# Window attention: values held as TensorE weights, probabilities streamed, output transposed

## The edit

The values become the stationary operand (32 columns for two heads: `HV = 2 * HD`, eight values, the ones column and seven zeros for each head), and the transposed probabilities are streamed, 64 columns for a window. The output comes out with channels on partitions and tokens along the free axis, so it needs no transpose. The sums now lie on one partition of each head's 16, so four new matmuls (`pe_sums`) bring them back to tokens on partitions, VectorE takes the reciprocal there, ScalarE repeats each 16 times (`act_wide`), four matmuls against the identity (`pe_shares`) turn that to the output's layout, and VectorE multiplies (`dve_ot`). ScalarE copies the undivided output out of PSUM first (`act_raw`). `w_proj` is laid out in the same 16-row steps, its bias on the row that holds the ratio 1. The last four pieces of the diff are the lists of TensorE, ScalarE and VectorE: `pe_shares` stands where `pe_proj` stood, and `pe_proj` comes after `pe_pv` of pair 2.

```diff
@@ -26,7 +26,7 @@
 UNCUT = B * (NW - 1)
 
 KEYS = NH * N
-HV = HD + 1
+HV = 2 * HD
 F = 4 * C
 EPS = 1e-5
 PIX = 16
...
@@ -162,8 +162,10 @@
         probs = sb("probs", [P, 2, NH, HALF])
         probs_t = sb("probs_t", [P, 2, NH // 2, P])
         row_max = sb("row_max", [P, 2, NH])
-        rec = sb("rec", [P, PAIRS * NH])
-        oa = sb("oa", [P, PAIRS, C])
+        pick = sb("pick", [P, NH])
+        raw = sb("raw", [P, 512])
+        rec = sb("rec", [P, PAIRS, NH])
+        rec_wide = sb("rec_wide", [P, PAIRS, NH * HV])
         ot = sb("ot", [P, 512])
         x1 = sb("x1", [P, 2, PAIRS, C])
         x1b = sb("x1b", [P, 2, PAIRS, C])
...
@@ -224,8 +227,9 @@
                     sp.dma_start(out, in_).then_inc(loaded, 16)
                 sp.wait_ge(zeroed, 3)
                 load(w_qkv[0:C, :], V["qkv_t"][k])
-                load(w_proj[0:C, :], V["proj_t"][k])
-                load(w_proj[C:C + 1, :], V["proj_b"][k:k + 1, :])
+                for h in range(NH):
+                    load(w_proj[h * HV:h * HV + HD, :], V["proj_t"][k, h * HD:h * HD + HD])
+                load(w_proj[HD:HD + 1, :], V["proj_b"][k:k + 1, :])
                 load(w_up[0:C, :], V["w1_t"][k])
                 load(w_down[:, :, :], V["w2_t"][k].rearrange("(f p) c -> p f c", p=P))
                 load(b_down[:, :], V["b2"][k:k + 1, :].broadcast_to([P, C]))
...
@@ -290,7 +297,7 @@
                 nc.vector.memset(v_blk[HALF:P, :, :, :, :], 0.0).then_inc(prep, 1)
                 nc.vector.memset(probs[:, :, :, :], 0.0)
                 nc.vector.memset(xa[:, :, :, :], 0.0)
-                for t in (xt, ot, xt2):
+                for t in (xt, xt2):
                     nc.vector.memset(t[C:P, :], 1.0)
                 if k == 0:
                     nc.vector.memset(patches[:, :, :, :], 0.0).then_inc(prep, 1)
...
@@ -455,6 +462,8 @@
             g = group.g
             pe.wait_ge(exp_ready, g * 4 + (p + 1))
             after(pe, pt_ready, g * 4 + (p - 1))
+            if p == 2:
+                after(pe, rec_ready, g)
             for hp in range(NH // 2):
                 i = nc.tensor.transpose(ps_pt[p % 2][:, hp * P:(hp + 1) * P],
                                         probs[:, p % 2, 2 * hp:2 * hp + 2, :].rearrange("p a b -> p (a b)"), ident[:, :])
...
@@ -465,20 +474,33 @@
             pe.wait_ge(pt_ready, g * 4 + (p + 1))
             if p == 0:
                 pe.wait_ge(v_ready, g + 1)
-                after(pe, oa_ready, g)
+                after(pe, raw_ready, g)
             for half in range(2):
+                w = 2 * p + half
                 for hp in range(NH // 2):
-                    at = (p * 4 + hp) * 2 * HV
-                    i = nc.tensor.matmul(ps_o[HALF * half:HALF * half + HALF, at:at + 2 * HV],
-                                         probs_t[:, p % 2, hp, HALF * half:HALF * half + HALF],
-                                         v_blk[:, u, 2 * p + half, hp, :], start=True, stop=True)
+                    i = nc.tensor.matmul(ps_o[2 * HV * hp:2 * HV * hp + 2 * HV, w * HALF:w * HALF + HALF],
+                                         v_blk[:, u, w, hp, :],
+                                         probs_t[:, p % 2, hp, HALF * half:HALF * half + HALF], start=True, stop=True)
             i.then_inc(pv_done, 1)
 
-        def pe_ot(pe, group):
+        def pe_sums(pe, group):
             g = group.g
-            pe.wait_ge(oa_ready, g + 1)
+            pe.wait_ge(raw_ready, g + 1)
+            last = isinstance(g, int) and g + 1 == GROUPS
+            pe.wait_ge(pt_ready, GROUPS * 4 if last else (g + 1) * 4 + 1)
+            for p in range(PAIRS):
+                at = p * NH
+                i = nc.tensor.matmul(ps_pt0[:, at:at + NH], raw[:, p * P:(p + 1) * P], pick[:, :], start=True, stop=True)
+            i.then_inc(sums_psum, 1)
+
+        def pe_shares(pe, group):
+
+            g = group.g
+            pe.wait_ge(wide_ready, g + 1)
             after(pe, h_ready, g * 2)
-            pe_transpose(pe, ps_d, oa).then_inc(ot_psum, 1)
+            for p in range(PAIRS):
+                i = nc.tensor.matmul(ps_d[:, p * P:(p + 1) * P], rec_wide[:, p, :], ident[:, :], start=True, stop=True)
+            i.then_inc(share_psum, 1)
 
         def pe_proj(pe, group):
             g = group.g
...
@@ -531,11 +553,18 @@
             after(act, pv_done, g * 4 + (p - 1))
             nc.scalar.copy(probs_t[:, p % 2, :, :].rearrange("p a b -> p (a b)"), ps_pt[p % 2][:, :]).then_inc(pt_ready, 1)
 
-        def act_ot(act, group):
+        def act_raw(act, group):
             g = group.g
-            act.wait_ge(ot_psum, g + 1)
-            after(act, proj_psum, g)
-            nc.scalar.copy(ot[0:C, :], ps_d[0:C, :]).then_inc(ot_ready, 1)
+            act.wait_ge(pv_done, g * 4 + 4)
+            after(act, ot_ready, g)
+            nc.scalar.copy(raw[:, :], ps_o[:, :]).then_inc(raw_ready, 1)
+
+        def act_wide(act, group):
+            g = group.g
+            act.wait_ge(rec_ready, g + 1)
+            after(act, share_psum, g)
+            nc.scalar.copy(rec_wide[:, :, :].rearrange("p a (h d) -> p (a h) d", d=HV),
+                           rec[:, :, :].rearrange("p a h -> p (a h)").unsqueeze(2).broadcast_to([P, PAIRS * NH, HV])).then_inc(wide_ready, 1)
 
         def act_xt2(act, group):
             g = group.g
...
@@ -585,15 +614,17 @@
                 i = nc.vector.tensor_copy(blk[HALF:P, half, :, :, HV:HV + HD], rows[:, :, 1:NH:2, :])
             i.then_inc(v_ready, 1)
 
-        def dve_oa(dve, group):
+        def dve_rec(dve, group):
             g = group.g
-            dve.wait_ge(pv_done, g * 4 + 4)
-            o = ps_o[:, 0:PAIRS * NH * HV].rearrange("p (a v) -> p a v", v=HV)
-            nc.vector.reciprocal(rec[:, :].unsqueeze(2), o[:, :, HD:HV]).then_inc(rec_ready, 1)
-            dve.wait_ge(rec_ready, g + 1)
-            after(dve, ot_psum, g)
-            nc.vector.tensor_tensor(oa[:, :, :].rearrange("p a (h d) -> p (a h) d", d=HD), o[:, :, 0:HD],
-                                    rec[:, :].unsqueeze(2).broadcast_to([P, PAIRS * NH, HD]), ALU.mult).then_inc(oa_ready, 1)
+            dve.wait_ge(sums_psum, g + 1)
+            after(dve, wide_ready, g)
+            nc.vector.reciprocal(rec[:, :, :], ps_pt0[:, 0:PAIRS * NH].rearrange("p (a h) -> p a h", h=NH)).then_inc(rec_ready, 1)
+
+        def dve_ot(dve, group):
+            g = group.g
+            dve.wait_ge(share_psum, g + 1)
+            after(dve, proj_psum, g)
+            nc.vector.tensor_tensor(ot[:, :], raw[:, :], ps_d[:, :], ALU.mult).then_inc(ot_ready, 1)
 
         def dve_x1(dve, group):
             g, u = group.g, group.odd
...
@@ -747,6 +778,7 @@
                 def step(do):
                     do(pe_scores, 0, 2)
                     do(pe_up, -2)
+                    do(pe_sums, -1)
                     do(pe_qk, 1)
                     do(pe_probs_t, 0, 1)
                     do(pe_pv, 0, 0)
...
@@ -754,15 +786,15 @@
                     do(pe_scores, 0, 3)
                     do(pe_v, 1)
                     do(pe_probs_t, 0, 2)
-                    do(pe_ot, -1)
                     do(pe_pv, 0, 1)
 
                     do(pe_scores, 1, 0)
-                    do(pe_proj, -1)
+                    do(pe_shares, -1)
                     do(pe_probs_t, 0, 3)
                     if k == 0:
                         do(pe_patch, 3)
                     do(pe_pv, 0, 2)
+                    do(pe_proj, -1)
 
                     do(pe_scores, 1, 1)
                     do(pe_down, -2)
...
@@ -775,13 +807,14 @@
             @block.scalar
             def _(act):
                 def step(do):
+                    do(act_raw, -1)
                     do(act_gelu, -2)
                     do(act_qk, 1)
                     do(act_exp, 0, 2)
                     do(act_pt, 0, 1)
+                    do(act_wide, -1)
 
                     do(act_pt, 0, 2)
-                    do(act_ot, -1)
                     do(act_exp, 0, 3)
 
                     do(act_pt, 0, 3)
...
@@ -797,13 +830,14 @@
             def _(dve):
                 def step(do):
                     do(dve_shift, 0, 2)
-                    do(dve_oa, -1)
+                    do(dve_rec, -1)
                     if k == 0:
                         do(lambda dve, group: norm_apply(dve, "pe", group, affine=True), 2)
 
                     do(dve_shift, 0, 3)
                     do(dve_v, 1)
                     do(dve_ln1_stats, 2)
+                    do(dve_ot, -1)
 
                     do(dve_shift, 1, 0)
                     do(dve_x1, -1)
```

More of the change, by code:

```diff
@@ L193, in swin_block @@
         p_psum, pt_ready, pv_done = sem("p_psum"), sem("pt_ready"), sem("pv_done")
-        rec_ready, oa_ready, ot_psum, ot_ready = sem("rec_ready"), sem("oa_ready"), sem("ot_psum"), sem("ot_ready")
+        raw_ready, sums_psum, rec_ready, wide_ready = sem("raw_ready"), sem("sums_psum"), sem("rec_ready"), sem("wide_ready")
```

(16 more changed lines are left out.)

## The program it belongs to

```python
qkv = (xw @ p['qkv_w'].T + p['qkv_b']).reshape(B_, N, 3, NH, HD).transpose(2, 0, 3, 1, 4)
q, k, v = (qkv[0], qkv[1], qkv[2])
attn = jnp.einsum('bhnd,bhmd->bhnm', q * SCALE, k)
attn = attn + p['rpb'][rpi].transpose(2, 0, 1)[None]
...
attn = jax.nn.softmax(attn, axis=-1)
o = jnp.einsum('bhnm,bhmd->bhnd', attn, v).transpose(0, 2, 1, 3).reshape(B_, N, C)
o = o @ p['proj_w'].T + p['proj_b']
```

## The kernel as it stood

| | |
|---|---|
| median of 3 runs | 11017.24 us |
| the profiled execution | 11042.21 us, its span 11040.5 us |
| TensorE matmul busy, weight loads busy | 82%, 57% of the span |
| VectorE, ScalarE, GpSimd busy | 55%, 32%, 40% of the span |
| 200 to 2300 us (first Swin block) | TensorE 2004.31 us, VectorE 1741.81 us, ScalarE 1211.42 us, GpSimd 1256.41 us busy; granted clock 1.00 |
| 3000 to 4500 us (second Swin block) | TensorE 1342.71 us, VectorE 970.94 us, ScalarE 806.46 us, GpSimd 757.92 us busy; granted clock 0.93 |
| VectorE L572, subtract of 128x392 from PSUM | x1024, 568 ns each |

### One profiled run, no edit

How to read it: one execution, slowest core, us unless ns; L and a number is a source line. 1 busy time by engine, 2 the same in 40 slices (tenths; PEclk the granted TensorE clock), 3 DMA queues, 4 the chain that set the end, 5 groups by cost and what they waited for, 6 DMA issues and landing times. The chain is left out here.

```text
span 11040.5 us, 240540 instructions
## 1 busy us (share of the span) xinstructions
PE 9099.0 (82%) x81314; PEld 6248.1 (57%) x81314; DVE 6052.6 (55%) x17569; ACT 3577.4 (32%) x6611; POOL 4401.9 (40%) x7166
## 2 busy tenths in 40 slices
PE   7999999987888888885998899799799588999400
PEld 5666666664555555553665566566566366777300
DVE  7888888866666666664333333333333376444322
ACT  4555555544555555552111111111111121222100
POOL 4656555544555555552000110001100176555655
PEclk9999999998999999996999999999999787555555
DMA  0000000000000000000000000000000012445599
GB/s 7 13 12 13 12 12 12 11 15 10 15 15 15 15 15 15 15 15 13 2 2 2 2 2 2 3 2 2 3 2 2 15 48 40 36 35 35 48 49 58
DMA packets 428783, 176.43 MB, mean 16 GB/s; under 512 B 367831, under 2 KB 407451, under 8 KB 428315
## 3 DMA queue, kind: packets, MB, share of 16 engines
q0 software_dynamic: 28928, 29.68, 8.5%
q1 hardware_dynamic: 398716, 139.05, 5.1%
q10 hardware_dynamic: 672, 0.80, 0.0%
HBM read 100.33 MB, written 94.77 MB: 18 GB/s over the span
## 5 line engine op out<-in xcount | busy, mean ns | idle before, releaser
L644 POOL TENSOR_SCALAR k_rows<-kt,head_mask 64x196 f32<-64x196 f32 x3840 | 1692.6, 458 | 1290.5 <-ACT kt L522 1264.2
L569 DVE TENSOR_REDUCE row_max<-bank 128x8 f32<-128x392 f32 x1024 | 576.3, 563 | 971.8 <-PE bank L448 960.2
L532 ACT COPY probs_t<-bank 128x512 f32<-128x512 f32 x1024 | 600.5, 586 | 1406.1 <-PE bank L459 1382.0
L448 PE MATMUL bank<-k_rows,q_rows 128*64 128x392 f32 x3840 | 1002.9, 547 | 4.8 <-POOL k_rows L644 4.5
L472 PE MATMUL bank<-v_blk,probs_t 128*64 128x18 f32 x16384 | 924.8, 214 | 0.7 <-DVE oa L595 0.7
L472 PEld LDWEIGHTS bank<-v_blk,probs_t 128*64 128x64 f32 x16384 | 822.8, 138 | 168.0 <-issue 159.4
L1518 POOL TENSOR_SCALAR f_d_ends<-f_dps,f_cnow 128x64 f32<-128x64 f32 x56 | 24.0, 445 | 1952.5 <-DVE f_dps L1432 1952.5
L368 POOL TENSOR_TENSOR ln_rstd<-ln_var,neghalf 128x4 f32<-128x4 f32 x512 | 519.5, 1015 | 578.9 <-DVE ln_var L345 578.9
L2069 POOL DMA_INDIRECT e_rows<-sorted_rows,e_index x512 | 533.1, 1041 | 436.8 <-DVE e_index L2061 298.4
L459 PE MATMUL bank<-ident,probs 128*128 128x128 f32 x4096 | 636.2, 278 | 62.8 <-ACT probs L526 62.4
L572 DVE TENSOR_TENSOR probs<-bank,row_max 128x392 f32<-128x392 f32 x1024 | 581.9, 568 | 106.5 <-DVE row_max L569 0.5
(11 more groups left out here) (393 smaller groups left out, 18184.2 us busy)
## 6 DMA issues: line engine op xcount, KB each, us to landing
answers<-e_res SPq DMA_DIRECT2D x128, 128.0 KB, 3.9
first<-xo SPq DMA_DIRECT2D x256, 49.0 KB
xa<-shifted_in SPq DMA_DIRECT2D x256, 49.0 KB
second<-xo SPq DMA_DIRECT2D x256, 49.0 KB
r_xg<-x_tokens SPq DMA_DIRECT2D x49, 256.0 KB, 2.8
sorted_rows<-r_packed SPq DMA_DIRECT2D x49, 256.0 KB, 2.1
c_xg<-x_tokens SPq DMA_DIRECT2D x49, 256.0 KB, 21.8
out<-c_res SPq DMA_DIRECT2D x49, 256.0 KB, 15.6
```

What stands on the lines that cost most here:

```text
L448: i = nc.tensor.matmul(ps_s[p % 2][HALF * half:HALF * half + HALF, 0:KEYS], q_rows[:, u, w, :], rows_of(group)[:, u, w, :, :].rearrange("p ...
L532: nc.scalar.copy(probs_t[:, p % 2, :, :].rearrange("p a b -> p (a b)"), ps_pt[p % 2][:, :]).then_inc(pt_ready, 1)
L569: nc.vector.tensor_reduce(row_max[:, p % 2, :], s, AX.X, ALU.max).then_inc(max_ready, 1)
L644: i = nc.gpsimd.tensor_scalar(rows_of(group)[0:C, u, windows, h, :], src_k, head_mask[:, h:h + 1], 1.0, ALU.mult, ALU.mult)
```

## Forecast, written ahead of the run

VectorE's queue from the scores of pair 3 to the normed rows was taken to set each step. 128 x (1.3 + 2.3) = 460 us slower, with some taken back by overlapping loads: 11450 us, 8 in 10 between 11230 and 11650.

## On the chip

Run time went up by 3.0%.

The changed kernel takes 11355.22 us (median; 11340.75 to 11358.84) against 11017.77 us: ratio 1.0304, 95% interval 1.0289 to 1.0319, so 337 us slower. The profiled execution has a span of 11357.1 us against 11040.5 us, 317 us more.

The account below looks back on a forecast made before the run.

Parts of the forecast that it names:

- the main reason: Both blocks: VectorE's nearly unbroken queue from the scores of pair 3 to the normed rows sets the step.
- the two terms of the sum: Loss a step: 1.3 us in the second block and 2.3 us in the first, times 128, giving 460 us.
- Cheaper value matmuls: TensorE's 16 value passes: about 0.5 us a pair instead of 0.8 us or so, 0.3 us less.
- TensorE's passes in all: TensorE over a step: cheaper values against added sums and shares, +0.4 us.
- The sums ahead of the scores of pair 3: Eight sum passes on TensorE, about 0.9 us; less one pair's saving, VectorE starts 0.6 us later.
- The multiply in the queue: New 128x512 multiply in VectorE's queue, about 0.7 us.
- The projection behind the patches: First block: projection behind the patches' 1.1 us, the residual waits for it, about 1 us more.
- The first block in all: First Swin block: 2.3 us more a step, the second block's loss plus the projection's delay.
- The second block, the step that failed: Second Swin block: about 1.3 us more a step, from VectorE's late start and the new multiply.
- The rival, that TensorE's added passes set the time: Work theory of the experiments: TensorE's added passes set the step, order does not count; no chance given.

## Review

### Why the prediction was right in total, and wrong in the second block

The forecast was 11450 us, between 11230 and 11650; the change measured 11355 us for 11018 before, slower by 3.0%. The direction and the main reason held; one of the two terms of the sum was much too large.

The main cause of the outcome: the change makes TensorE's value matmuls cheaper, which was not what the step waited for, and makes inputs late to VectorE's queue, which was. In the first block a step went from 18.56 to 20.83 us, 288 of the profile's 317 us, at a granted clock of 0.99 to 1.00 in both kernels. In a step of that block TensorE's busy time stayed as it was, 17.70 and 17.86 us, and its idle time went from 0.89 to 2.93 us. That order and not work is the cause for most of the total is shown: with the same passes, only the sums issued behind the scores of pair 3 and the reciprocal behind VectorE's shift of that pair, the kernel took 11162.6 us, 193 us less than the change. At full clock this is 0.6 us a step in each block, an estimated 150 us; the rest came with the clock, which in the second block rose from 0.94 to 0.99.

The rest of the loss is not taken apart. With the projection moved ahead of the patches as well, the kernel took 11145.4 us, still 128 us more than before. At full clock its steps are then 19.3 to 19.6 us in the first block and 18.7 to 18.9 us in the second, where the kernel before has 18.5 to 18.6 us in both. Whether this is the new multiply and reciprocal in VectorE's queue or TensorE's added passes, no run separates.

Point by point:

- **Cheaper value matmuls.** Forecast: 0.8 us a pair to 0.5 us, from passes with 32 weight columns in another layer. Measured: 0.36 us for sixteen passes (0.71 us before). The Trainium skill, "TensorEngine Tiling (Array Packing)", section "Performance Considerations", advises just this swap with column tiling where the streamed dimension is 64 or less; the trace agrees on the matmuls, and the time of the kernel shows that this was not the price that counted.
- **TensorE's passes in all.** Forecast 0.4 us more a step; measured 0.16 us more busy time.
- **The sums ahead of the scores of pair 3.** Forecast: 0.9 us on TensorE, VectorE's queue 0.6 us later. Measured: 0.81 us, and VectorE's first operation of the queue starts 6.38 us after the step's first scores (1515.90 - 1509.52) where it started 5.83 us after them (1501.74 - 1495.91), so 0.55 us later. What was not seen: GpSimd's masked keys come late with them, and TensorE waits 0.69 us for these.
- **The multiply in the queue.** Forecast 0.7 us, measured 0.69 us; but a wait of 0.53 us for the shares stands before it, which the sum did not have.
- **The projection behind the patches.** Forecast about 1 us more in the first block; the residual sum waits 1.02 us for it. Moved ahead of the patches the wait is gone, and at full clock the step falls from 20.7 to about 20.1 us, 0.6 us and not 1 us. In a fast step of that kernel TensorE no longer waits for the second norm; it waits 0.56 us for the probabilities of pair 2, 0.70 us for GpSimd's masked keys and 0.34 us for VectorE's multiply.
- **The first block in all.** Forecast 2.3 us, measured 2.27 us. This is in part luck: the delays of VectorE's queue in the trace come to 0.55 (the late start) + 0.53 (the wait for the shares) + 0.69 (the multiply) + 1.02 (the wait for the projection) = 2.79 us. Some of it went into slack that the forecast did not see either: in the kernel before, the second norm's step on GpSimd had waited for that engine to finish its keys (ready at 1510.59 us, begun at 1511.18 us: 0.59 us); in the change it begins 0.09 us after it is ready.
- **The second block, the step that failed.** The forecast was 1.3 us a step, the sum of the 0.6 us by which VectorE starts late and the 0.7 us of the multiply; measured 0.28 us. The wait for the shares (0.54 us) and the slack on GpSimd (0.58 us before, 0.09 us after) are in this block too, and about cancel. Two more things were left out.

  First, at full clock the change costs 0.8 us: 18.5 us a step in the kernel before when useless TensorE passes held its clock, 19.3 to 19.5 us in the changed kernel, in its own steps at full clock as in a run with the projection early and such passes. The normed multiply that ends the queue fell from 1.22 to 0.45 us. Before, it started while GpSimd copied the residual and ended only 0.29 us after GpSimd's next addition (3514.80 us and 0.71 us long); in the change it ran through, and that addition took 0.90 us instead. The Trainium skill, "SBUF — State Buffer", section "Who interferes with whom", says that a VectorE operation with two SBUF inputs contends with a GpSimd operation that reads SBUF, and that the order of issue decides which of the two is blocked. The trace agrees that one of them pays, 1.22 and 0.71 us one way, 0.45 and 0.90 us the other. That the order decides it, the trace does not show: in both kernels the multiply's start stands ahead of the addition's, by 0.22 us before and by 0.13 us after. Why the multiply is held up when it starts 0.13 us into GpSimd's copy and not when it starts 0.23 us into it stays open; no run moved the copy or the addition.

  Second, the kernel before did not run that block at full clock: with eight useless TensorE passes a step, where TensorE stood idle, it took 10857.5 us instead of 11022.2 us. It lost 1.3 us a step to the clock (19.83 - 18.52); the change, at 20.11 us, loses some 0.8 us to it (20.11 - 19.33, the mean step of the run with the projection early and useless passes). That difference of 0.5 us flatters the change, and 0.8 - 0.5 us is about what was measured.

The rival, that TensorE's added passes set the time, falls with the run that only moved the sums, and with one that left out the softmax's division: at full clock its TensorE was busy some 1.9 us less a step than in the kernel before (15.85 us for 17.70), and its step was 0.2 us shorter (18.39 us for 18.59). What the clock does is a second cause in its own right: the early projection, better at full clock, took 11516 us because the first block's granted clock fell from 0.99 to 0.85.

### What to carry to other kernels

Before making an engine's work cheaper, follow the queue that the step ends on, and place every new piece by when that queue needs its output: here the same work in another order was worth 193 us, clock included. Read step lengths one by one with the granted clock of each; two lengths that alternate at different clocks are one kernel in two clock states, and a mean hides it. Where TensorE has idle time and a low clock, try useless matmuls in the idle time first: one call of them a step made the kernel before 1.5% faster, while every version of the change stayed slower than it. It is a thing to try and not a rule: in the change with the projection early they left the granted clock of the whole span at 0.842 to 0.858 in four of five executions, and the time at 11463 to 11616 us.

### What the runs showed of the hardware

TensorE's clock fell without any long wait. In the first block of the change with the early projection, TensorE's longest wait between 500 and 2000 us was 0.7 us, and the granted clock of the block was 0.85; in the changed kernel the waits were longer, up to 1.2 us, and the clock was 0.99. In the second block of the kernel before, with a wait of 1.88 us in a step, it was 0.93. So the longest wait does not tell which kernel keeps the clock.

A projection of eight passes took 0.94 us at full clock in the kernel before (1505.49 to 1506.43); the sums, also eight passes with 128x128 float32 weights, took 0.81 us with 8 streamed columns instead of 64. So nearly all of this time does not depend on the columns. Sixteen passes with 32 weight columns and 64 streamed ones took 0.36 us, 22.5 ns each.
